# Long cross attention: a first-pass unit reads 32 rows of the array instead of 128, in an order that changes rows from unit to unit

### Which function is being tuned?

```python
# D_MODEL = 128, NUM_HEADS = 16, HEAD_DIM = 8; q: (32, 64, 128), k = v = ctx: (32, 1601, 128)
qh = _split_heads(q @ Wq.T + bq)
kh = _split_heads(k @ Wk.T + bk)
vh = _split_heads(v @ Wv.T + bv)
scores = jnp.einsum('bhqd,bhkd->bhqk', qh, kh) * scale
attn = jax.nn.softmax(scores, axis=-1)
out = jnp.einsum('bhqk,bhkd->bhqd', attn, vh)
out = out.transpose(0, 2, 1, 3).reshape(B, S, D_MODEL)
return out @ Wo.T + bo
```

### What was edited?

The first-pass matmul takes only the 32 array rows of the group in which its two heads lie, from the query tile and from the keys. The rows left out held zeros in the query tile. Within a chunk the pairs are taken in the order 0, 2, 4, 6, 1, 3, 5, 7, so that successive units use the row groups 0, 1, 2, 3, 0, 1, 2, 3. The maximum is stored at the pair's own place. PE_ORDER, the number of matmuls and the VectorE work stay as they are.

```diff
+        def pair_of(i):
+
+            return i % 4 * 2 + i // 4
+
...
                 def row_max(n, u, src):
                     c, j = divmod(u, PAIRS)
+                    j = pair_of(j)
...
                 def first(n, par, u, dst):
                     c, j = divmod(u, PAIRS)
+                    j = pair_of(j)
                     a, w = CK[c]
                     if u == 0:
                         pe.wait_ge(q_first_spread, n + 1)
-                    if j == 0:
+                    if u % PAIRS == 0:
                         pe.wait_ge(k_ready, n * NC + c + 1)
                     w += w % 2
-                    nc.tensor.matmul(dst[:, 0:w], q_bd_r[par][:, j * Q:(j + 1) * Q], k_hi[:, a:a + w],
-                                     start=True, stop=True).then_inc(first_in_psum, 1)
+                    rows = slice(j // 2 * 32, j // 2 * 32 + 32)
+                    nc.tensor.matmul(dst[:, 0:w], q_bd_r[par][rows, j * Q:(j + 1) * Q], k_hi[rows, a:a + w],
+                                     start=True, stop=True, skip_group_check=True).then_inc(first_in_psum, 1)
```

### What does the profiler show before the change?

The page is one execution under the profiler, slowest core; times in us unless marked ns, Lnnn a source line. Parts: engine busy times, 40 slices in busy tenths (PEclk is TensorE's granted clock), DMA queues, the critical chain, the costliest instruction groups (busy, mean ns, idle before and its releaser), DMA issues. The chain is left out here.

```text
span 1943.8 us, 49926 instructions
## 1 busy us (share of the span) xinstructions
PE 1673.3 (86%) x17554; PEld 1264.5 (65%) x17554; DVE 1216.7 (63%) x2907; ACT 960.7 (49%) x1834; POOL 615.6 (32%) x722
## 2 busy tenths in 40 slices
PE   6867547699668999999999999999987968886998
PEld 4643325366436888888888888888865545553666
DVE  4553846355556777777877777877736766654232
ACT  3434123344115777777777777777752323321332
POOL 3321046200115444433444433444304433332000
PEclk9776779799788999999999999999998986666999
DMA  1010011200214545545545545545411010001100
GB/s 45 21 46 11 16 32 34 78 18 26 67 31 117 121 122 127 126 122 120 132 122 128 125 122 119 131 122 130 107 42 39 11 38 14 25 12 58 32 16 17
DMA packets 101877, 137.28 MB, mean 71 GB/s; under 512 B 27480, under 2 KB 71704, under 8 KB 101278
## 3 DMA queue, kind: packets, MB, share of 16 engines
q1 hardware_dynamic: 101790, 136.13, 27.6%
HBM read 46.87 MB, written 10.49 MB: 30 GB/s over the span
## 5 line engine op out<-in xcount | busy, mean ns | idle before, releaser
L1812 DVE TENSOR_REDUCE xattn_part_max<-xattn_ring 128x1 f32<-128x400 f32 (+1 forms) x1024 | 523.3, 567 | 159.5 <-PE xattn_ring L1934 156.3
L1779 ACT ACTIVATE xattn_expo<-xattn_ps_b 128x512 f32<-128x512 f32 (+1 forms) x832 | 455.2, 599 | 168.5 <-PE xattn_ps_b L1957 127.6
L1957 PE MATMUL xattn_ps_b<-xattn_q_block,xattn_k_block 104*128 104x256 f32 (+1 forms) x1664 | 339.1, 300 | 7.3 <-DMA xattn_k_block<-xattn_k_lo 6.6
L1934 PE MATMUL xattn_ring<-xattn_k_hi,xattn_q_bd_r 128*128 128x400 f32 (+1 forms) x1024 | 332.3, 380 | 4.9 <-DVE xattn_part_max L1812 3.2
L1957 PEld LDWEIGHTS xattn_ps_b<-xattn_q_block,xattn_k_block 104*128 104x128 f32 (+1 forms) x1664 | 279.7, 187 | 37.8 <-issue 14.3
L1712 POOL TENSOR_TENSOR xattn_k_lo<-xattn_k_full,xattn_k_hi 128x400 fp32r<-128x400 f32 (+1 forms) x128 | 139.0, 1086 | 475.2 <-ACT xattn_k_full L1751 470.4
L1972 PE MATMUL xattn_ps_o<-xattn_expo,xattn_v 128*32 128x128 f32 x6656 | 209.6, 275 | 0.1
L1934 PEld LDWEIGHTS xattn_ring<-xattn_k_hi,xattn_q_bd_r 128*128 128x128 f32 x1024 | 177.0, 191 | 42.6 <-issue 20.3
L1972 PEld LDWEIGHTS xattn_ps_o<-xattn_expo,xattn_v 128*32 128x32 f32 x6656 | 174.8, 110 | 45.6 <-ACT xattn_expo L1779 26.4
L1922 PE MATMUL xattn_ring<-xattn_w_kv,xattn_c 128*128 128x128 f32 (+1 forms) x832 | 116.9, 279 | 0.0
L1918 PE MATMUL xattn_ring<-xattn_c,xattn_w_kv 128*128 128x400 f32 (+1 forms) x256 | 109.5, 509 | 6.0 <-DMA xattn_block_mask<-block_mask 6.0
(11 more groups left out here) (400 smaller groups left out, 2746.9 us busy)
## 6 DMA issues: line engine op xcount, KB each, us to landing
xattn_k_block<-xattn_k_hi SPq DMA_DIRECT2D x256, 100.1 KB, 2.2
xattn_c<-ctxT SPq DMA_DIRECT2D x32, 800.5 KB, 4.2
xattn_k_block<-xattn_k_hi SPq DMA_DIRECT2D x256, 100.0 KB, 2.2
xattn_k_block<-xattn_k_lo SPq DMA_DIRECT2D x128, 100.1 KB, 2.2
xattn_k_block<-xattn_k_lo SPq DMA_DIRECT2D x128, 100.0 KB, 2.2
ffn0m_w<-moe_w SPq DMA_DIRECT2D x2, 1024.0 KB, 6.2
ffn1m_w<-moe_w SPq DMA_DIRECT2D x2, 1024.0 KB, 6.2
xattn_x<-x SPq DMA_DIRECT2D x16, 64.0 KB, 2.0
```

The costliest lines, as they stand in the source:

```text
L1779: nc.scalar.activation(expo[n % EXPOS][0:kn, half * 512:half * 512 + 512], ps_b[0:kn, h % SCORES], ACT.Exp).then_inc(exp_ready, 1)
L1812: nc.vector.tensor_reduce(part_max[:, j, c:c + 1], src[:, 0:CK[c][1]], AX.X, ALU.max).then_inc(first_max, 1)
L1934: nc.tensor.matmul(dst[:, 0:w], q_bd_r[par][:, j * Q:(j + 1) * Q], k_hi[:, a:a + w], start=True, stop=True).then_inc(first_in_psum, 1)
L1957: m = nc.tensor.matmul(ps_b[0:kn, h % SCORES, blk % 2 * BC:(blk % 2 + 1) * BC], k_block[par][:, blk, k0:k0 + kn], q_block[par][:, blk * BC ...
```

### How long did it take before?

| | before |
|---|---|
| median of 3 runs | 1951.88 us (1951.34 to 1954.65) |
| profiled execution, its own time | 1945.58 us |
| span of the profile | 1943.8 us |
| PE busy | 1673.3 us (86%), 17554 matmul records |
| DVE busy | 1216.7 us (63%) |
| ACT busy | 960.7 us (49%) |
| granted TensorE clock, mean of the span | 0.902 |

### Faster or slower?

Run time went up by 17.1%.

The changed kernel takes 2286.48 us (median of 4 runs, 2284.02 to 2290.55) against 1951.61 us before in the same series: a ratio of 1.1714 with a 95% interval of 1.1693 to 1.1736, 335 us more. The profiled execution took 2290.55 us, its span is 2288.8 us, and the mean granted clock of the span fell from 0.902 to 0.82.

A forecast was written before the change was run, and what follows sets the result against it. TensorE was taken to bound the long cross attention. Eleven followers saving 124 ns each give 44 us over 32 batches; less a quarter to a third for VectorE, 31 us remain: 1921 us, 1890 to 1952 in 8 of 10 cases.

The forecast's parts named there:

- The overlap that it counted on: Long cross attention: neighbouring first-pass units on different rows run at the same time; with perfect overlap 64 us in all.
- a unit standing alone between second-pass steps should cost this still: First pass of the long cross attention: a lone unit on fewer rows still takes 183 ns.
- the rival: Fewer rows or new VectorE waits lower this stage's clock to 0.95: 45 us more, about 1966 us; slower had 0.11.
- the 31 us of gain: Long cross attention: what remains of 44 us saved by overlap after a quarter to a third goes to VectorE.
- a limit of the weight loads: Each first-pass unit still loads its own 128 weight columns, 59 ns, so a follower saves about 124 ns, 44 us in all.
- waits for its maxima: VectorE's maximum takes 567 ns a unit; with four banks earlier units may wait, taking back a quarter to a third.

### Why was the prediction wrong?

The prediction was 1921 us, in a range of 1890 to 1952, and the change took 2286.48 us. The overlap that it counted on is real, but two of its other steps carried it to the wrong side.

**Main cause.** A first-pass unit on 32 rows stands among matmuls on 104 or 128 rows, and each border between the two shapes costs TensorE about 0.2 us, as much as a unit itself (183 ns). With one such unit alone in each batch, the way from the step before it to the unit after it grew from 0.66 to 1.05 us. The changed kernel has 21 runs of one to three units in a batch, and besides the borders its granted clock fell, from 1.00 to 0.82 in this stage. A batch grew from 26.66 to 37.63 us, by 10.97, and the two parts can be told apart:

- *Borders, less the overlap: 4.9 us a batch.* In the second part of the batch, from the unit behind the first large group of value products on, the clock stayed at 1.00, and it grew from 15.95 to 18.48 us, by 2.53. The first part, from 1000.44 to 1011.15 us in the trace before, grew from 10.71 to 13.06 us, by 2.35, when the units used 64 rows and the clock was 1.00; a border costs the same there (0.38 us to the next step, 0.37 with 32 rows). A check by other runs: with only the 12 lone units on 32 rows a batch at full clock grew by 3.8 us, with only the 20 units in runs by 0.9, together 4.7.
- *The clock: 6.1 us a batch.* The same 143 matmul records of the first part took 13.06 us at a clock of 1.00 and 19.15 us in the changed kernel at a mean of 0.64.

Over the 31 batches whose first pass stands in this order these are 151 and 189 us, together 340, for 345 between the two profiled executions and 335 between the medians.

**The step that failed first** is "a unit standing alone between second-pass steps should cost this still", 183 ns. It takes 0.37 us to the next step, and the way from the step before it to the unit grows as well, from 0.24 to 0.44 us. The trace before already had a sign: from a unit behind a group of value products, which use 32 columns, to the next step there were 0.29 us (1011.15 to 1011.44), not 0.19. That the array is slow to change between shapes could have been asked there.

**The step that failed second** is the size of the rival. A lower clock because of fewer rows in use was named as the strongest way to a slower time, but at 0.95 and with the 31 us of gain left in. The measured clock is 0.82, and it came with a batch that the borders made longer and not shorter. With 64 rows in place of 32, and as many borders, the clock was 0.96 and the time 2147.43 us, so the number of rows moves the clock. It doesn't do so alone: with 20 units on 32 rows in only 9 runs the clock stayed at 1.00 from 700 to 1400 us, and with 12 lone units it was 0.98. Neither the rows nor the borders alone account for the fall; how the two act together stays open. All these runs but the changed kernel's own are single executions.

**The overlap was underrated.** It was taken at 124 ns for each of the 11 followers, by a limit of the weight loads, 59 ns each. Three neighbours took 0.39 us where one takes 0.37 and where three took 0.55 before, and their three weight loads took 0.19 us together, no longer than one. So a follower is nearly free; at the price of a unit, 0.18 us, eleven save about 2.0 us a batch. With the pairs in their own order, where 8 of the 11 followers share the row group of the unit before, two neighbours took 0.56 us and the kernel 2360.83 us. The Trainium skill, in "TensorE: Matmul & The Clock Gate", section "Why this matters for your kernels", says that small matmuls on distinct row groups run at the same time and that a single one of 32 rows takes as long as one of 128. For the overlap the trace agrees (0.39 us for three). For the single matmul it agrees only within a run of the same shape, where a neighbour on the same row group cost 0.19 us; between second-pass steps the distance to the next start doubled, from 0.19 to 0.37 us.

**VectorE took nothing back.** The prediction gave a quarter to a third of the gain to waits for its maxima. TensorE became slower instead of faster, VectorE's busy share fell from 76 to 54% (1200 to 1300 us), and the term never came into play.

**Not a cause:** the order of the pairs. With the new order alone, on 128 rows, the kernel took 1952.37 us, and its batches were as long as before.

### What carries over to other kernels?

Using fewer rows of the array pays only between matmuls that use the same shape: count the borders between shapes (here about 0.2 us each, a long matmul's own time) against the followers that overlap (0.18 us each), and group the small ones into long runs before narrowing them. In runs of two and three a batch still lost 0.9 us; an estimate from 0.39 us for the two borders and 0.18 for a follower puts the break-even just above three units in a run, and no longer run was measured. A matmul that is narrowed without an overlapping neighbour gains nothing and pays twice. And where TensorE is the bound, look at what a change does to its clock as well: a PE that reads 100% busy can hide both the stops and a halved clock, which show in the number of records in a stretch and in the distances of starts.

### What did the runs show of the hardware that was not expected?

- Going from the 104 rows of a second-pass step to 32 rows and back costs 0.39 us in all, and with 64 rows the distances are the same (0.38 us to the next step, 0.37 with 32); projections in halves of 64 columns cost 0.29 us a step in the mean.
- At such a border the weight load starts with its matmul (1025.83) and no longer 0.12 us ahead of it, under the matmul in front.
- The granted clock fell to half for about 14 of 37.6 us in every batch with PE's records back to back, at 32 rows (0.82 in the mean), and less at 64 rows (0.96).
- Neighbours on different row groups, each writing all 128 partitions of another PSUM bank, ran together at nearly no extra cost: 0.39 us for three, 0.37 us for one. On the same row group the second cost its full 0.19 us.
- In the kernel with halved projections, with some more instructions in TensorE's loop, PE paused for 2.5 to 3.5 us once in two batches, and the clock fell to half each time. For 5 of 11 pauses the profile shows no cause, and for the others it names the transfer of keys; the cause stays open.
